# Order of two kinds of attention matmuls on the two halves of TensorE's rows

### What does this kernel compute?

```python
xn = _layernorm(x)
q, k, v = (xn @ Wq), (xn @ Wk), (xn @ Wv)            # heads of 16
scores = einsum('bqhd,bkhd->bhqk', q, k)             # causal: -inf above the diagonal
attn = softmax(scores / sqrt(16), axis=-1)
ctx = einsum('bhqk,bkhd->bqhd', attn, v)
x + ctx @ Wo + bo + ffn(xn)                          # ffn: (silu(xn @ Wg.T) * (xn @ Wu.T)) @ Wd.T
```

### What was edited?

In a beat, the matmuls were issued as first-pass unit 0 with second-pass unit 0 (one on each half), then first-pass unit 1 with second-pass unit 1. Afterwards both first-pass units are issued first, one on each half, then both second-pass units. The signal of an unmasked first-pass pair comes after its own last matmul, ahead of the second-pass units. The waits for both score banks stand after the first-pass matmuls and ahead of both second-pass units. Masks, products with v, the list of beats and the other engines' programs stay.

```diff
-                for k in range(PAIR):
-                    if second:
+                for o in range(nm):
+                    for k in range(PAIR):
+                        mm = max_matmul(r, i, k, o)
+                if nm and not masks:
+                    mm.then_inc(m_done, 1)
+                if second:
+                    for k in range(PAIR):
                         free_score_bank(r2, g2, u + k)
-                    for o in range(max(nm, ns)):
-                        if o < nm:
-                            mm = max_matmul(r, i, k, o)
-                            if k and o == nm - 1 and not masks:
-                                mm.then_inc(m_done, 1)
-                        if o < ns:
-                            mm = score_matmul(r2, g2, u + k, o)
-                            if o == ns - 1 and not diags:
-                                mm.then_inc(s_done, 1)
+                for o in range(ns):
+                    for k in range(PAIR):
+                        mm = score_matmul(r2, g2, u + k, o)
+                        if o == ns - 1 and not diags:
+                            mm.then_inc(s_done, 1)
```

### What does the profiler show before the change?

The page is one execution under the profiler, slowest core; times in us unless marked ns, Lnnn a source line. Parts: engine busy times, 40 slices in busy tenths (PEclk is TensorE's granted clock), DMA queues, the critical chain, the costliest instruction groups (busy, mean ns, idle before and its releaser), DMA issues.

```text
span 808.2 us, 16393 instructions
## 1 busy us (share of the span) xinstructions
PE 730.2 (90%) x6240; PEld 481.2 (60%) x6240; DVE 528.1 (65%) x646; ACT 431.4 (53%) x790; POOL 484.1 (60%) x180
## 2 busy tenths in 40 slices
PE   3999868988988988998998898898999999999998
PEld 3877735444444444444444444444469988998897
DVE  5666497777777777787787777787125554555353
ACT  2544403676676666677667677667942332224312
POOL 3431999999999999999999992000005320333030
PEclk9999955999999999999999999999999999999999
DMA  8999996146156256247336426610144255324500
GB/s 255 328 393 399 329 310 173 34 112 87 49 105 102 52 87 119 41 82 119 60 62 119 78 54 109 91 33 27 36 131 143 73 159 159 105 73 140 156 26 26
DMA packets 72014, 101.79 MB, mean 126 GB/s; under 512 B 24544, under 2 KB 47376, under 8 KB 71952
## 3 DMA queue, kind: packets, MB, share of 16 engines
q1 hardware_dynamic: 68784, 97.80, 47.3%
q10 hardware_dynamic: 3168, 3.15, 1.2%
HBM read 58.09 MB, written 42.21 MB: 124 GB/s over the span
## 4 chain that ended last, share of the span: by engine, by line
PE 71%; ACT 8%; DMA 7%; DVE 7%; SPq 3%; issue 2%; POOL 1%; DVEq 0%; ACTq 0%; POOLq 0%
PE ps L507 28%; PE ps L662 17%; PE ps L569 15%; ACT ering L805 7%; PE ps L555 5%; PE ps L580 5%; DVE mx L929 4%; DMA context<-ctx_sb 2%; DMA xin<-in_L_attn_x 2%; SPq L395 1%; DMA per_sum<-one_over_sums 1%; DMA kst<-qk_parts 1%; SPq L380 1%; DMA w_raw<-in_L_attn_Wo 1%; PE ps L516 1%
## 5 line engine op out<-in xcount | busy, mean ns | idle before, releaser
L929 DVE TENSOR_REDUCE mx<-ps 128x2 f32<-128x1024 f32 (+2 forms) x320 | 349.6, 1115 | 106.8 <-PE ps L555 61.8
L805 ACT ACTIVATE ering<-ps 128x512 f32<-128x512 f32 x576 | 307.0, 612 | 170.8 <-PE ps L555 136.5
L569 PE MATMUL ps<-kst,qst 48*128 48x512 f32 (+3 forms) x768 | 240.7, 424 | 55.0 <-ACT ering L805 30.7
L1043 POOL TENSOR_SCALAR lut_tmp<-idx,lut_b 128x1408 f32<-128x1408 int32 (+1 forms) x45 | 232.7, 5171 | 4.6
L569 PEld LDWEIGHTS ps<-kst,qst 48*128 48x128 f32 x768 | 115.9, 196 | 195.9 <-DVE mx L929 76.0
L580 PE MATMUL ps<-qst,kst 50*128 50x512 f32 (+3 forms) x768 | 222.8, 394 | 0.9 <-ACT ering L805 0.9
L662 PE MATMUL ps<-ering,vg 128*32 128x512 f32 (+3 forms) x1536 | 164.2, 515 | 1.0 <-ACT ctx_sb L811 0.5
L1045 POOL TENSOR_TENSOR wf<-wf,lut_tmp 128x1408 f32<-128x1408 f32 (+1 forms) x45 | 147.7, 3282 | 3.8
L580 PEld LDWEIGHTS ps<-qst,kst 50*128 50x128 f32 x768 | 113.1, 189 | 9.5 <-ACT ering L805 7.4
L1061 POOL TENSOR_TENSOR cx<-cx,per_sum 128x1024 f32<-128x1024 f32 x8 | 19.9, 2481 | 125.1 <-DMA per_sum<-one_over_sums 125.1
L823 ACT ACTIVATE gated<-ps 128x512 f32<-128x512 f32 (+1 forms) x48 | 28.7, 597 | 110.7 <-PE ps L507 110.7
(11 more groups left out here) (80 smaller groups left out, 927.7 us busy)
## 6 DMA issues: line engine op xcount, KB each, us to landing
qk_parts<-parts SPq DMA_DIRECT2D x32, 512.0 KB, 8.5
qst<-qk_parts SPq DMA_DIRECT2D x96, 128.0 KB, 4.6
kst<-qk_parts SPq DMA_DIRECT2D x96, 128.0 KB, 6.6
context<-ctx_sb SPq DMA_DIRECT2D x16, 512.0 KB, 5.9
xn_turned<-xth SPq DMA_DIRECT2D x8, 512.0 KB, 8.1
xn_turned<-xtl SPq DMA_DIRECT2D x8, 512.0 KB, 8.8
v_rows<-v_sb SPq DMA_DIRECT2D x8, 512.0 KB, 9.7
vg<-v_rows SPq DMA_DIRECT2D x32, 128.0 KB, 6.1
```

The lines of the kernel that those rows point to most:

```text
L569: return nc.tensor.matmul(ps_m[i % MBANKS][:, p, o * w:(o + 1) * w], qst[r][rows, heads[o] // PAIR, qb * P:(qb + 1) * P], kst[r][rows, hea ...
L805: nc.scalar.activation(ering[:, u % ERING], unit_bank(r, g, u), ACT.Exp, scale=SCALE).then_inc(exp_done, 1)
L929: nc.vector.tensor_reduce(dst, ps_m[i % MBANKS][:, :, 0:n * w].rearrange("p e (h k) -> p e h k", k=w), AX.X, ALU.max).then_inc(reduced, 1)
L1043: then(nc.gpsimd.tensor_scalar(dst, idx[:, c0:c1], float(v), lut_b[:, v:v + 1], ALU.is_equal, ALU.mult))
```

### How fast was the old version?

| what | value |
|---|---|
| median of 3 runs | 805.14 us (804.87 to 810.2) |
| profiled execution | 809.97 us, span 808.2 us |
| PE busy | 730.2 us (90% of the span) |
| PEld busy | 481.2 us (60%) |
| DVE busy | 528.1 us (65%) |
| ACT busy | 431.4 us (53%) |
| POOL busy | 484.1 us (60%) |
| chain that ended last, by engine | PE 71%, ACT 8%, DMA 7%, DVE 7% |
| chain, by line | L507 28%, L662 17%, L569 15%, L805 7%, L555 5%, L580 5%, L929 4% |

### What was expected?

Phase 2 was taken as bound by TensorE's in-order list. Gains of 0.35 and 0.1 less 0.3 us in 16 groups gave 2.4 us; with a little for matmuls no longer waiting for a bank, 802 us, range 789 to 813.

### Faster or slower?

The edit cost 3.9% of the run time.

| | before | after |
|---|---|---|
| median | 805.93 us (804.87 to 810.2, 4 runs) | 837.84 us (835.58 to 841.93, 4 runs) |
| profiled execution, span | 808.2 us | 835.6 us |
| ratio after to before | | 1.0391, 95% interval 1.0335 to 1.0447 |

The account below looks back on a forecast made before the run.

Parts of the forecast that it names:

- first-pass matmuls that no longer wait for a bank: First-pass matmuls now issued ahead of the score-bank wait: a little gain, unpriced, taking the forecast to 802 us.
- Masked beats: Beats with diagonal scores: these are signalled after their masks in both orders, so no cost was counted.
- The late signal to ScalarE: First of two unmasked score units signalled up to 0.35 us later; next beat's second bank free later, about 0.3 us a group.
- The early signal to VectorE: Unmasked first-pass pair signalled 0.35 us earlier; pays where a beat waits for the maxima, about 0.35 us in each group.
- Equal widths: Beats with a first-pass unit narrower than the score beside it get equal widths: 0.1 us a group gained.
- The strongest way to slower: ScalarE's late start repeats in three or four beats a group: about 818 us; slower by over 1% had chance 0.18.

### Why was the prediction wrong?

Main cause: the wait for both score banks ahead of both second-pass units. A score bank is a PSUM bank that a second-pass matmul writes and ScalarE reads; there are three, used in turn, and TensorE's list takes two units in each of its beats. The loops of the change put the two waits together so that the two units can start side by side. The second unit's bank comes free only when ScalarE has done the unit three before it, the first unit of the beat before; in the old order the first unit of the beat was already issued by then. With the wait taken unit by unit, and the first-pass pair still first, the kernel took 807.64 us, 1.0015 of the kernel before (0.9995 to 1.0035), against 1.0391 for the change. The old order with nothing but the common wait put in took 844.52 us, 1.0451. So the wait is enough to make a loss, and without it the loss is gone.

A group below is the work for four heads, a sixteenth of the attention phase; an undisturbed group is one in which the granted clock did not fall. It took 29.05 us before and 29.98 after the change.

Point by point:

- **The missing term.** The forecast summed earlier signals to VectorE and later signals of the first unmasked second-pass unit to ScalarE, and it priced the common wait nowhere. It reasoned that the first unit would be at most one side-by-side pair (0.35 us) late, and it even counted a little gain for first-pass matmuls that no longer wait for a bank. In fact that wait moved to both second-pass units and grew from 26.0 to 47.2 us per 400: the first unit, too, now waits for the exponential that frees the second unit's bank. In the three beats in a row whose second-pass units carry no mask, TensorE stands for 0.59 and 0.52 us, and ScalarE, which ran through six units in 3.08 us where the waits are separate, stops after every second one. With separate waits an undisturbed group takes 29.15 us, with the common one 29.98: 0.83 us a group, 13 us in 16 groups. Of the 0.83 us, 0.46 lie in five unmasked beats (2.04 to 1.95 and 3.39 to 3.02 us), the rest in the masked ones.
- **Masked beats**, whose second-pass units cross the diagonal, were called neutral, since these units are signalled after their masks in both orders. They are not quite: in four places with a wait for a bank they take 0.04 to 0.09 us longer, 0.31 us a group in all, and with separate waits that is gone. In the chain of waits the second-pass matmul starts 0.14 us after the exponential with the common wait, and 0.04 us after it with separate waits. Why the start after a common wait is later stays open.
- **The clock was left out.** TensorE's granted clock fell from 1.00 to 0.50 (2.4 to 1.2 GHz) at the end of the three unmasked beats, for example at 210.9 us, after TensorE had been busy for only 0.94 of 1.90 us. It stood there for 40.4 us in the profiled execution against 6.8 before; that is 13.8 us of the phase. With the first-pass pairs of three beats issued twice, more work in the same gaps, the clock stayed at 1.00 and the kernel took 820.82 us in place of 837.84. The Trainium skill, "TensorE: Matmul & The Clock Gate", section "A second HAM failure mode: psum-queue depth-cycling", tells of a kernel whose short idle times between groups of matmuls, as it cycles through PSUM banks, let the clock swing between its two levels. This trace agrees: TensorE waited 0.59 and 0.52 us for PSUM banks in front of the fall at 210.9 us, and the seven falls that begin after 150 us all do so 25.6 to 26.2 us behind the matmul that turns the maxima of their group, in the last of the three unmasked beats or right at its end. The two falls of the kernel before lie in the same place (25.6 and 25.9 us), so the change made falls there frequent rather than new.
- **The late signal to ScalarE** was forecast at 0.3 us a group. With separate waits, where it is left without the common wait, the beats grew by 0.22 us in the two unmasked beats and 0.17 us in the three: 0.39. The mechanism was right, the size a little small. With the gain from VectorE beside it, it leaves the kernel at 1.0015, so it is not what made the loss.
- **The early signal to VectorE** was forecast at 0.35 us a group and gave 0.23 (2.91 to 2.68 us in the three beats around TensorE's wait for VectorE): right in kind, half again too large.
- **Equal widths** were allowed 0.1 us a group. The beat with a first-pass unit of 384 columns beside 512 took 0.71 us before and 0.72 after, and the two beats with the narrowest first-pass units took 1.41 us in both. There was no gain.
- **The strongest way to slower** that the forecast named was ScalarE's late start, repeated in three or four beats, at 818 us. The engine was right; the price left out both the full wait and the clock.

The longer undisturbed groups thus account for 14.1 us and the clock for 13.8 us of the 27.9 us that the phase lost in the two profiled executions.

### What carries over to other kernels?

When an edit regroups instructions of an in-order engine, list which waits each one now stands behind: two waits moved ahead of a pair tie the first instruction to the slower of two buffers. With a ring of three buffers and units taken in twos, waiting for both at once means that nothing of the next pair is begun until the first buffer of this pair has been read; here the consumer stopped after every pair. Look then at the granted clock, since short waits of TensorE close to one another may cost as much again as the waits themselves (13.8 us beside 14.1 here).

### What did the runs show of the hardware?

Behind products with v, the first two side-by-side pairs of matmuls of 512 columns start 0.33 to 0.34 us apart, whether the two halves hold units of one kind (296.42 and 296.76 after the change) or of two (320.35 and 320.69 before). Further on a pair can be cheaper than the 0.35 us of the forecast: the next one often starts only 0.23 to 0.24 us later, and where the first-pass pair was issued twice, its second copy started 0.24 to 0.30 us after the first. Idle time of TensorE was not only lost time: adding matmuls whose results are overwritten made the changed kernel 17 us faster, since the clock then stayed at 2.4 GHz. A fall is not tied to each such stretch: after the change about every second group had one for most of the phase, though the groups in between hold the same waits. And with the common wait put into the old order the groups were longer (31.13 us), but the clock stood at 0.5 for only 23.9 us in place of 40.4.
